# First attention of a six-stage kernel: value products on four column tiles, two staging buffers for the rotation

### What is the reference?

```python
def _L0_attn_ref(X, Wq, Wk, Wv, Wo):
    Bs, Ts, C = X.shape                      # 2, 256, 512
    H, Hkv = (NUM_HEAD, NUM_KV_HEAD)         # 32, 8
    dh = C // H                              # 16
    G = H // Hkv                             # 4
    Q = apply_rope((X @ Wq).reshape(Bs, Ts, H, dh))
    K = apply_rope((X @ Wk).reshape(Bs, Ts, Hkv, dh))
    V = (X @ Wv).reshape(Bs, Ts, Hkv, dh)
    Qh = Q.transpose(0, 2, 1, 3).reshape(Bs, Hkv, G, Ts, dh)
    Kh = K.transpose(0, 2, 1, 3)
    Vh = V.transpose(0, 2, 1, 3)
    scores = jnp.einsum('bkgtd,bksd->bkgts', Qh, Kh) / jnp.sqrt(jnp.float32(dh))
    scores = jnp.where(causal[None, None, None], scores, -jnp.inf)
    attn = jax.nn.softmax(scores, axis=-1)
    out = jnp.einsum('bkgts,bksd->bkgtd', attn, Vh)
    out = out.reshape(Bs, H, Ts, dh).transpose(0, 2, 1, 3).reshape(Bs, Ts, C)
    return out @ Wo
...
    x = x + _L0_attn_ref(_layernorm(x, axis=-1), L0_attn_Wq, L0_attn_Wk, L0_attn_Wv, L0_attn_Wo)
    x = x + _L0_xattn_ref(_layernorm(x, axis=-1), ctx_4096, ...)
    x = x + _L0_ffn_ref(_layernorm(x, axis=-1), ...)
    x = x + _L1_attn_ref(_layernorm(x, axis=-1), ...)
    x = x + _L1_xattn_ref(_layernorm(x, axis=-1), ctx_4096, ...)
    x = x + _L1_ffn_ref(_layernorm(x, axis=-1), ...)
```

### What does the change do?

Query and key staging become pairs of buffers, used in turn. TensorE projects two tiles ahead instead of one, ScalarE completes a tile ahead of turning the one before, and of the six copies of a turned tile ScalarE takes five instead of four, VectorE one instead of two. The products of four key heads are made together, each on its own column tile: four groups of three parts, in steps 8 to 10, 14 to 16, 20 to 22 and 26 to 28; `PT0` becomes a ring of nine steps. GpSimd holds its passes over the output weights and the context until the rotation's last split. The context's high part now lies on its raw form, and the probabilities move to the place that this frees. In the plan of the fourth and fifth stages projections go behind the products of the same step; only the fifth has such a step, step 1 (its projections are at steps 12, 1, 4 and 8, the products at odd steps).

```diff
 HEADS0 = (0, 2, 4, 6, 1, 3, 5, 7)
-ACT_TURNS = (0, 2, 4, 5)
-DVE_TURNS = (1, 3)
+ACT_TURNS = (0, 1, 2, 4, 5)
+DVE_TURNS = (3,)
...
     late = {s: [] for s in range(NQT)}
-    for h in range(REP):
-        late[q_steps[h]].append(("q", h, int(h == 0)))
     for c in range(n_ktr):
...
         late[s % NQT].append(("pv", p, -(s // NQT)))
+    for h in range(REP):
+        late[q_steps[h]].append(("q", h, int(h == 0)))
     for h in range(REP):
...
         r = region(R0)
-        C2h = r("C2h", [P, 2, KC, D], F32R)
+        P0 = r("P0", [P, 3, 8, P])
+        r = region(R0 + size([P, 2, KC, D], F32))
+        C2h = at("C2h", [P, 2, KC, D], F32R, r.end)
         C2raw = r("C2raw", [P, 2, KC, D])
...
         STAGE0_END = r.end
+        QP = [QP, at("QP1", [P, H0, 64], F32R, STAGE0_END)]
+        KP = [KP, at("KP1", [P, KV0, 2 * 64], F32R, STAGE0_END + size([P, H0, 64], F32))]
         Vz = at("Vz", [P, NT, KV0, 32], F32, XTH_AT)
...
         nmax0 = at("nmax0", [P, 4, 8], F32, RR_AT + 1024)
-        PT0 = at("PT0", [P, 2, 3, 2, 4, P], F32, WQKV_AT)
-        assert size([P, 2, 3, 2, 4, P], F32) <= 2 * size([P, KC, QKV0], F32)
-        r = region(STAGE0_END)
-        P0 = r("P0", [P, 3, 8, P])
+        PT0 = at("PT0", [P, 9, 2, 4, P], F32, WQKV_AT)
+        r = region(max(STAGE0_END, WQKV_AT + size([P, 9, 2, 4, P], F32)))
         RBC = r("RBC", [P, 2, D])
...
             pool.memset(onecol[:, :], 1.0).then_inc(consts, 1)
-            pool.memset(QP[:, :, :].bitcast(F32), 0.0).then_inc(consts, 1)
-            pool.memset(KP[:, :, :].bitcast(F32), 0.0).then_inc(consts, 1)
+            for i in range(2):
+                pool.memset(QP[i][:, :, :].bitcast(F32), 0.0).then_inc(consts, 1)
+                pool.memset(KP[i][:, :, :].bitcast(F32), 0.0).then_inc(consts, 1)
             pool.memset(magic[:, :], MAGIC).then_inc(consts, 1)
-            pool.wait_ge(consts, 5)
+            pool.wait_ge(consts, 7)
             norm_pool(pool, LN1)
...
             pool.wait_ge(ld_wo0, 16)
+            pool.wait_ge(qp_lo, 2 * NT)
             pool.wait_ge(cb, 5)
...
                                ACT.Copy).then_inc(pj_raw, 1)
-            projected(0)
-            for t in range(NT):
+            def doubled(t):
+                q, k = QP[t % 2], KP[t % 2]
                 act.wait_ge(qp_hi, 2 * t + 2)
-                act.activation(QP[:, :, 32:48], QP[:, :, 0:16].bitcast(F32), ACT.Copy)\
+                act.activation(q[:, :, 32:48], q[:, :, 0:16].bitcast(F32), ACT.Copy)\
                     .then_inc(qp_dup, 1)
-                act.activation(KP[:, :, 16:32], KP[:, :, 0:16].bitcast(F32), ACT.Copy)\
+                act.activation(k[:, :, 16:32], k[:, :, 0:16].bitcast(F32), ACT.Copy)\
                     .then_inc(qp_dup, 1)
-                act.activation(KP[:, :, 64:96].rearrange("p k (s d) -> p k s d", d=DH0),
-                               KP[:, :, 0:16].bitcast(F32).unsqueeze(2)
+                act.activation(k[:, :, 64:96].rearrange("p k (s d) -> p k s d", d=DH0),
+                               k[:, :, 0:16].bitcast(F32).unsqueeze(2)
                                .to_broadcast([P, KV0, 2, DH0]), ACT.Copy).then_inc(qp_dup, 1)
-                if t + 1 < NT:
-                    projected(t + 1)
+            def turned_qk(t):
                 for i in ACT_TURNS:
                     n = 6 * t + i
...
                                    PS[n % 4].rearrange("p (k n) -> p k n", n=P),
                                    ACT.Copy).then_inc(kq_act, 1)
+            projected(0)
+            projected(1)
+            doubled(0)
+            for t in range(NT):
+                if t + 1 < NT:
+                    doubled(t + 1)
+                if t + 2 < NT:
+                    projected(t + 2)
+                turned_qk(t)
             def exps0(u):
...
                 act.wait_ge(t0_done, 2 * u + 1)
-                if u >= 6:
-                    act.wait_ge(pv0_done, 3 * (u // 3 - 1))
-                act.activation(PT0[:, (u // 3) % 2, u % 3, 0, :, :],
+                if u >= 9:
+                    act.wait_ge(pv0_done, 3 * ((u - 9) // 6) + 3)
+                act.activation(PT0[:, u % 9, 0, :, :],
                                PS[4].rearrange("p (k n) -> p k n", n=P), ACT.Copy).then_inc(t0_act, 1)
...
                     for j in range(4):
-                        src = QP[:, 8 * i + 2 * j:8 * i + 2 * j + 2, :].rearrange("p h d -> p (h d)") \
-                            if i < 4 else KP[:, 4 * (i - 4) + j, :]
+                        src = QP[t % 2][:, 8 * i + 2 * j:8 * i + 2 * j + 2, :]\
+                            .rearrange("p h d -> p (h d)") if i < 4 else KP[t % 2][:, 4 * (i - 4) + j, :]
                         ins = pe.transpose(PS[n % 4][:, j * P:(j + 1) * P], src.bitcast(F32),
...
             project0(0)
+            project0(1)
             for t in range(NT):
-                if t < NT - 1:
-                    project0(t + 1)
+                if t < NT - 2:
+                    project0(t + 2)
                 turn_qk(t)
...
                     ins.then_inc(t0_done, 1)
-            def pv0(m, part):
-                b = m // 4
+            def pv0(g, part):
+                b = g // 2
                 if part == 0:
-                    pe.wait_ge(t0_act, m + 1)
-                    pe.wait_ge(t0_dve, dve_turns(3 * m))
-                    if m == 0:
+                    pe.wait_ge(t0_act, 2 * g + 2)
+                    pe.wait_ge(t0_dve, dve_turns(6 * g + 5))
+                    if g == 0:
                         pe.wait_ge(vz, 1 + 2 * NT)
-                else:
-                    pe.wait_ge(t0_dve, dve_turns(3 * m + 2))
-                if m == 4 and part < 2:
+                if g == 2 and part < 2:
                     pe.wait_ge(o0_mul, part + 1)
                 out, tile = PS[6 + int(part > 0)], 2 * b + int(part == 2)
-                for j in range(2):
-                    kv = HEADS0[(2 * m + j) % 8]
-                    col = slice(32 * (kv // 2), 32 * (kv // 2) + 32)
+                for j in range(4):
+                    kv = HEADS0[(4 * g + j) % 8]
+                    row = 32 * (kv // 2)
+                    dst = out[row:row + 32, :].rearrange("p (e h n) -> p e h n", e=2, n=P)
+                    u = 6 * g + 3 * (j // 2)
                     if part == 0:
-                        dst = out[col, :].rearrange("p (e h n) -> p e h n", e=2, n=P)
-                        src = PT0[:, m % 2, 0, :, 2 * j:2 * j + 2, :]
+                        src = PT0[:, u % 9, :, 2 * (j % 2):2 * (j % 2) + 2, :]
                     else:
-                        dst = out[col, :].rearrange("p (e h n) -> p e h n", e=2, n=P)
-                        src = PT0[:, m % 2, 1 + j, :, part - 1:4:2, :]
+                        src = PT0[:, (u + 1 + j % 2) % 9, :, part - 1:4:2, :]
                     ins = pe.matmul(dst, Vz[:, tile, kv, :], src, start=(kv % 2 == 0 and part < 2),
                                     stop=(kv % 2 == 1 and part != 1))
...
                     spread(1)
-                for part, m in ((0, u - 4), (1, u - 5), (2, u - 6)):
-                    if m >= 0 and m % 3 == 0 and m < 24:
-                        pv0(m // 3, part)
+                if u >= 8 and (u - 8) % 6 < 3:
+                    pv0((u - 8) // 6, (u - 8) % 6)
...
                 v.wait_ge(rp, 4 * t + 4)
-                if t >= 1:
-                    v.wait_ge(kq_tr, 6 * t)
-                v.tensor_scalar(QP[:, :, 0:16], RR[:, 0:H0, :], 0.25, None, ALU.mult)\
+                if t >= 2:
+                    v.wait_ge(kq_tr, 6 * (t - 1))
+                q, k = QP[t % 2], KP[t % 2]
+                v.tensor_scalar(q[:, :, 0:16], RR[:, 0:H0, :], 0.25, None, ALU.mult)\
                     .then_inc(qp_hi, 1)
-                v.tensor_copy(KP[:, :, 0:16], RR[:, H0:40, :]).then_inc(qp_hi, 1)
+                v.tensor_copy(k[:, :, 0:16], RR[:, H0:40, :]).then_inc(qp_hi, 1)
                 v.wait_ge(qp_hi, 2 * t + 2)
-                v.scalar_tensor_tensor(out=QP[:, :, 16:32], in0=RR[:, 0:H0, :], scalar=0.25,
-                                       in1=QP[:, :, 0:16].bitcast(F32), op0=ALU.mult,
+                v.scalar_tensor_tensor(out=q[:, :, 16:32], in0=RR[:, 0:H0, :], scalar=0.25,
+                                       in1=q[:, :, 0:16].bitcast(F32), op0=ALU.mult,
                                        op1=ALU.subtract).then_inc(qp_lo, 1)
                 both = [P, KV0, 2, DH0]
-                v.tensor_tensor(KP[:, :, :].rearrange("p k (c s) -> p k c s", c=2)[:, :, :, 32:48],
+                v.tensor_tensor(k[:, :, :].rearrange("p k (c s) -> p k c s", c=2)[:, :, :, 32:48],
                                 RR[:, H0:40, :].unsqueeze(2).to_broadcast(both),
-                                KP[:, :, 0:16].bitcast(F32).unsqueeze(2).to_broadcast(both),
+                                k[:, :, 0:16].bitcast(F32).unsqueeze(2).to_broadcast(both),
                                 ALU.subtract).then_inc(qp_lo, 1)
```

(44 more changed lines are left out.)

### What does the profiler show before the change?

How to read it: one execution, slowest core, us unless ns; L and a number is a source line. 1 busy time by engine, 2 the same in 40 slices (tenths; PEclk the granted TensorE clock), 3 DMA queues, 4 the chain that set the end, 5 groups by cost and what they waited for, 6 DMA issues and landing times.

```text
span 1533.4 us, 25763 instructions
## 1 busy us (share of the span) xinstructions
PE 1428.3 (93%) x7720; PEld 1215.8 (79%) x7720; DVE 935.9 (61%) x1846; ACT 597.1 (39%) x1301; POOL 788.9 (51%) x869
## 2 busy tenths in 40 slices
PE   7898789899999999999978999999999999999958
PEld 6555687688888888888767889888898989898845
DVE  7777785566665656657553574646556564656544
ACT  4774562433343433334223343434333343424311
POOL 2912353756556655655354563736464655646330
PEclk9999899999999999999999999999999999999978
DMA  4100351677777867777732664655647474746640
GB/s 157 49 1 15 137 179 56 216 255 233 247 227 251 262 215 239 241 247 250 240 111 82 204 220 152 201 168 171 199 146 230 135 234 141 235 132 211 194 129 28
DMA packets 200462, 269.85 MB, mean 176 GB/s; under 512 B 12594, under 2 KB 144050, under 8 KB 199890
## 3 DMA queue, kind: packets, MB, share of 16 engines
q1 hardware_dynamic: 200402, 269.12, 54.8%
HBM read 167.36 MB, written 101.71 MB: 175 GB/s over the span
## 4 chain that ended last, share of the span: by engine, by line
PE 79%; DVE 9%; issue 5%; ACT 3%; DMA 3%; POOL 1%; ACTq 0%; SPq 0%; POOLq 0%; DVEq 0%
PE bank L863 20%; PE bank L747 17%; PE bank L748 16%; PE bank L749 16%; PE bank L1882 3%; PE bank L1909 2%; PE bank L837 1%; DVE negm L1046 1%; DMA moved<-PR 1%; DMA PD<-moved 1%; ACT P L1562 1%; PE bank L1815 1%; PE bank L1788 1%; PE bank L1732 1%; POOL PR L1177 1%
## 5 line engine op out<-in xcount | busy, mean ns | idle before, releaser
L1177 POOL TENSOR_SCALAR PR<-PR,lrec 128x768 f32<-128x768 f32 x256 | 234.1, 915 | 448.4 <-DVE lrec L1059 448.4
L863 PE MATMUL bank<-PT,V 128*128 128x256 f32 x1536 | 364.2, 388 | 24.2 <-issue 23.4
L863 PEld LDWEIGHTS bank<-PT,V 128*128 128x128 f32 x1536 | 290.8, 195 | 64.1 <-issue 26.8
L1067 DVE STREAM_TRANSPOSE PT<-PD 128x768 f32<-128x768 f32 x256 | 248.4, 971 | 50.2 <-DMA PD<-moved 48.3
L953 ACT ACTIVATE PR<-bank,nmx,qsc 128x768 f32<-128x768 f32 x128 | 127.1, 993 | 291.2 <-DVE nmx L1051 287.2
L957 ACT ACTIVATE PR<-bank,negm 128x768 f32<-128x768 f32 x128 | 115.5, 902 | 253.5 <-DVE negm L1054 248.2
L747 PE MATMUL bank<-KTh,qTh 128*128 128x512 f32 (+1 forms) x512 | 187.5, 366 | 13.9 <-ACT PR L953 5.6
L748 PE MATMUL bank<-KTl,qTh 128*128 128x512 f32 (+1 forms) x512 | 173.1, 338 | 0.0
L749 PE MATMUL bank<-KTh,qTl 128*128 128x512 f32 (+1 forms) x512 | 172.7, 337 | 0.0
L1054 DVE TENSOR_REDUCE negm<-bank 128x1 f32<-128x768 f32 x128 | 121.3, 948 | 29.4 <-PE bank L749 27.1
L1046 DVE TENSOR_REDUCE negm<-bank 128x1 f32<-128x768 f32 x128 | 121.0, 946 | 15.7 <-PE bank L749 14.5
(11 more groups left out here) (255 smaller groups left out, 2989.0 us busy)
## 6 DMA issues: line engine op xcount, KB each, us to landing
moved<-PR SPq DMA_DIRECT2D x256, 384.0 KB, 2.9
PD<-moved SPq DMA_DIRECT2D x256, 384.0 KB, 3.6
WQraw<-in_wq SPq DMA_DIRECT2D x64, 256.0 KB, 3.9
WOraw<-in_wo SPq DMA_DIRECT2D x64, 256.0 KB, 4.1
WKVraw<-in_wkv SPq DMA_DIRECT2D x16, 512.0 KB, 4.6
GUraw<-in_gu SPq DMA_DIRECT2D x8, 896.0 KB, 5.2
WDraw<-in_wd SPq DMA_DIRECT2D x7, 512.0 KB, 3.3
C2raw<-in_ctx SPq DMA_DIRECT2D x1, 2048.0 KB, 10.7
```

Of the source, the lines that this page charges most:

```text
L863: ins = pe.matmul(m[:, 0:2 * P], V[:, base + k, :], PT[:, i % 2, k, :], start=(k == 0), stop=(k == KT6 - 1))
L1067: v.transpose(dst.rearrange("p k (c j) -> p c k j", c=4), PD[:, t % 4, :].rearrange("p (c k i) -> p c k i", c=4, i=32))\
L1177: pool.tensor_scalar(PR[:, t % 4, :], PR[:, t % 4, :], lrec[:, t % 4:t % 4 + 1], 1.0, ALU.mult, ALU.mult).then_inc(s.pn, 1)
```

### How fast was the old version?

| what | value |
|---|---|
| time, median of 3 runs | 1533.01 us (1532.73 to 1539.72) |
| profiled execution | 1535.21 us, span 1533.4 us |
| busy over the span | TensorE 93%, VectorE 61%, ScalarE 39%, GpSimd 51% |
| first tile's projection starts | 13.09 us |
| scores of the first attention start | 48.94 us |
| its output projection starts | 130.19 us |
| busy in 61.05 to 92.39 us (31.34 us) | TensorE 30.10, VectorE 25.01, ScalarE 26.53, GpSimd 22.64 us |
| a part of the products at 75.83 us | next instruction of TensorE starts at 76.81 us |
| GpSimd's clearing of KP | 0.95 us |

### Did it help?

The kernel now needs 0.63% less time.

The change takes the kernel from 1533.12 to 1524.38 us (medians), a ratio of 0.9937 with a 95% interval of 0.9918 to 0.9956. The profiled execution of the changed kernel took 1522.36 us with a span of 1520.6 us.

What follows compares the result with a forecast made beforehand. Where the change acts, the round trip between engines was taken as the bound, with TensorE nearly full. Products 7 plus rotation 4.4 less clearing 0.7 gave 10.7 us saved, so 1522.5 us, range 1517 to 1529.

Steps and rivals of the forecast that it cites:

- The projection moved behind the products: Last attention (fifth stage): the projection's move in the plan was counted as zero.
- a sum of squares that now follows its projection: Last attention, strongest way to slower: copy and square exposed, 1.2 us in each of eight head groups, 9.6 us; slower 0.05.
- Rotation: First attention: two buffers let VectorE rotate on instead of waiting; scores start at about 44.5 instead of 48.94, 4.4 us saved.
- GpSimd's clearing of a second pair of staging buffers: Ahead of the first normalisation: clearing takes 1.80 and 0.95 us, of which about 0.7 us reaches the end.
- Products: First attention: 24 parts become 12, 0.9 us saved in each of eight pairs of key heads, 7 us.
- The premise: First attention's products: four column tiles take TensorE about as long as two, 0.98 us a part.
- the 7.8 us expected for every pair of key heads: First attention's steady part: 7.8 us per pair instead of 8.70, above TensorE's 7.2 and ScalarE's 7.4 because buffering is short.

### Why the time came out as predicted, and for another reason

The forecast was 1522.5 us, and the change measured 1524.38 against 1533.12. The total held by luck; the sum behind it did not. It put 10.7 us on the first attention (1533.01 less 10.7 is 1522.3, which the forecast gave as 1522.5) and nothing on the fifth stage. It came out nearly the other way round: the fifth stage's order alone is worth 7.0 us.

**The main cause is the order of the plan in the fifth stage.** That line alone, put into the kernel before, took it from 1533.53 to 1526.53 us (ratio 0.9954, interval 0.9937 to 0.9970). With that line alone put back, the changed kernel took 1533.51 us (ratio 0.9997, 0.9984 to 1.0010). The mechanism is one wait in each of eight head groups: TensorE idled 8.2 us in all ahead of the query projection of step 1, until VectorE had read the turned keys' low part out of the bank that the projection was to use, and 0.3 us with the products of the same step issued first. TensorE's records follow the program's order, so the ready products behind the waiting projection waited too.

**The projection moved behind the products was counted as zero; this step failed.** Only a cost was looked for, a sum of squares that now follows its projection with one score tile between. That cost is small: TensorE's idle time ahead of the sums of squares grew from 1.7 to 2.7 us in all eight groups, not 1.2 us in each. The gain stood in the trace of before, in a single row among TensorE's groups: the query projection's 8.2 us of idle time, all of it ended by VectorE's read of the keys' low part (KTl).

**Rotation: 4.4 us were forecast, and 0.7 us against them for GpSimd's clearing of a second pair of staging buffers.** The rotation itself, from first projection to first scores, fell from 35.85 to 32.52 us, 3.33 us: right in kind. The clearing was mis-sized: the first projection starts 2.62 us later. With the second pair cleared behind the norm it starts at 12.99 us and the scores at 45.13 instead of 48.23. Two things make the delay. GpSimd's reciprocal roots come later, the last at 9.95 instead of 8.79 us, because it clears until 6.14 us; and the last normalisation on VectorE then falls into GpSimd's own pass over the weights and takes 2.02 us instead of 0.55. So of 3.33 us saved only 0.71 reached the scores in this trace. The second of the two is not there in every execution: with the same start, in the kernel with the order put back, GpSimd's pass began 0.16 us behind the normalisation, which took 0.55 us, and the projection started at 13.95, 0.86 us late.

**Products: 7 us were forecast, 1.96 came.** The stretch from first scores to output projection fell from 81.25 to 79.29 us. The premise was right: a part with four heads costs TensorE 1.00 us, with two it cost 0.98, and TensorE is relieved of twelve parts. The Trainium skill says on the page "TensorEngine Tiling (Array Packing)", under Tiling Modes, Key Properties, that different tiles can run their weight loads and matmuls in parallel; the trace agrees, with eight records of 512 columns in 1.00 us. What failed is the step from TensorE's sum to the time: the 7.8 us expected for every pair of key heads came from TensorE's and ScalarE's busy times, but a pair is a round trip between engines. Before, two of a pair's three parts lay on that trip, and it took 8.70 us. Now a pair holds two parts or one in turn. With two, both lie on the trip, and it takes 8.72. With one, the trip runs through VectorE's copies and maxima: the first such pair takes 7.60, but later ones take 8.07 and 9.03, with VectorE's reciprocals or the splitting of finished outputs on it. With the parts set apart so that only one of two stays on the trip, the pair of 8.72 us takes 8.49, and VectorE's maxima and copies set it.

**What stays open.** The first attention ended 2.67 us earlier in the trace of the changed kernel and 3.92 us earlier in that with the order put back (126.27), yet the latter kernel's time shows no gain, within -2.5 to +1.5 us of 1533.5. Added to a kernel that already has the new order, the same rework took the median from 1526.53 to 1524.38 us. So what the rework is worth at the end is open, between nothing and some 2 us. From the fourth stage's first products to the fifth's first sum of squares the traces differ by up to 3.6 us without an edit there (530.4 us before, 531.3 changed, 534.0 with the order back), as much as the rework gains in the first stage. Why is not shown.

### What carries over to other kernels?

In a saturated in-order engine, look at every wait just ahead of it, however small its row, and ask whether the next unit in the queue was ready: swapping two units that use different banks can be worth more than halving the number of parts of an engine's work. Work taken off an engine shortens a loop only in those turns in which it lay on the round trip, and clearing more buffers at the start costs time if the first chain waits for the same engine.

### What did the runs show of the hardware that was not expected?

GpSimd and VectorE slow each other. Timeline of the changed kernel:

```profile
10.70 1.80 POOL L1408 TENSOR_TENSOR Wqkvl<-Wqkvraw,Wqkvh 128x768 fp32r<-128x768 f32 x1
...
10.77 2.02 DVE L687 TENSOR_SCALAR XN<-X,mv,rstd 128x512 f32<-128x512 f32 x1 [0.44 <-POOL rstd L694]
...
13.31 3.11 DVE L1981 TENSOR_TENSOR Wqkvl<-Wqkvraw,Wqkvh 128x768 fp32r<-128x768 f32 x2
```

And of the kernel with the order put back, which has the same start:

```profile
10.77 0.55 DVE L687 TENSOR_SCALAR XN<-X,mv,rstd 128x512 f32<-128x512 f32 x1 [0.44 <-POOL rstd L694]
...
10.93 2.06 POOL L1408 TENSOR_TENSOR Wqkvl<-Wqkvraw,Wqkvh 128x768 fp32r<-128x768 f32 x1 [0.19 <-ACT Wqkvh L1520]
```

The normalisation that takes VectorE 0.55 us otherwise took 2.02 beside GpSimd's pass over the weights, which had begun 0.07 us earlier and took 1.80. Where the pass began 0.16 us behind the normalisation, that took 0.55 and the pass 2.06. In a third execution, of the kernel with the parts apart, the pass began 0.06 us behind, and the normalisation took 2.15. So a shift of a tenth of a microsecond in the order of start was worth some 1.5 us of the first chain. Of VectorE's two passes over the weights in the changed kernel the first, beside GpSimd's second, took 2.25 us, and the other, when GpSimd worked only on single columns, 0.95. The Trainium skill names this on the page "GPSIMD Engine Reference", Specifications: the SBUF interfaces are shared with VectorE, with contention for VectorE's instructions in a 2-port perf mode or with two SBUF inputs. The passes over the weights have two such inputs and agree; the normalisation reads one tile, and no row shows the mode in which it ran.
